# Hough sums moved between partitions by TensorE, images taken four and four, and a 3x3 convolution in 32x32 tiles

## The chip, the cores and the metric

The kernel runs on the 8 cores of one Trainium2 chip. Every core runs the same program on all eight images, with its own image first, and writes the result of its own image. A run's time is the device time in microseconds of the slowest core. The hardware profile is one execution, and its rows are of the slowest core, core 5. Engines in the rows: PE is TensorE (PEld its weight loads), DVE is VectorE, ACT is ScalarE, POOL is GpSimd, SP is SyncE; a q behind the name is that engine's sequencer.

## What is computed

The input x is 8 images of 128 channels and 32 x 32 pixels. The first layer is a Hough block, the second a Haar block with gates.

```python
y   = conv1x1(x, W_to, b_to)                              # 128 -> 32 channels
ht  = einsum('bcp,pq->bcq', relu(y), vote) / total        # vote: 1024 pixels x 2670 (rho, theta), of 0 and 1
z   = conv(ht, W_filt, 9 taps along rho) + b_filt
z   = relu(batchnorm(z, gamma_f, beta_f))                 # over all 8 images
iht = einsum('bcq,pq->bcp', z, vote) / W
h2  = conv3x3(concatenate([y, iht]), W_cat) + b_cat       # 64 -> 32 channels
yy  = conv1x1(h2, W_from, b_from)                         # 32 -> 128 channels
x1  = batchnorm(x + yy, gamma, beta)                      # over all 8 images
out = haar_block(x1)                                      # every core: its own image
```

`vote` is an input. The kernel uses its part that can be other than zero for these sizes, and looks at the rest of it to see that it is zero (the "pieces"); were it not, a branch on every engine would take a general path.

## The kernel before, in words

The eight images are two groups (g) of four (j). 32 channels of four images fill the 128 partitions: partition 32j + c holds channel c of image j. TensorE works through the program in this order, and every other engine has an order of its own, written by hand; semaphores connect them.

- `project_in` (L551): y for both groups, 32-column tiles of TensorE, one for each image; `transposes_r` (L566) puts relu(y) with pixels on partitions.
- `hough(c)` (L590): the sums for rows of rho with remainder c modulo 4, for both groups, in 32 matmuls; `vote_totals` (L605) gives the divisor.
- The sums stand with images on partitions and are wanted with the four remainders there. ScalarE and VectorE copy them to `ht` (L858, L1176), and SyncE's `move(c)` (L388) copies them to `htm` by 16 DMAs. VectorE and GpSimd multiply by `total` (L343), ScalarE rounds to `ht4` (L858), VectorE forms the remainder (`ht4_lo`, L1193).
- The convolution along rho (L661) is 9 matmuls for each image.
- `conv3` (L612) is the 3x3 convolution. Its input holds three row shifts of 32 channels on 96 partitions. For y these are made by 9 DMAs and copies (`img_y`, L337 and L858), for iht by 24 DMAs (`img_i`, L332). Four images run in four 32-column tiles. Its seven first steps for y stand ahead of the convolution along rho, the other five in the gaps of the batch norm's statistics and just behind.
- Back projection: `transposes` (L685), `back` (L703) with tiles of the transposed vote matrix (`tiles`, rounded on VectorE, L1189). ScalarE writes the result to `pad` (L875).
- Behind the back projection TensorE reads a flag and takes a branch (L328, L727), which jumps over the general path. Then come the iht part of the 3x3 convolution and `project_h2` (L802): three matmuls of rounded parts for each half image.
- VectorE adds the result to x (L1313), ScalarE sums its squares (L1043). Then the batch norm and the Haar block.

SyncE issues nearly all loads, in its own order, and waits there for the buffers to come free: x, the votes, the first tiles (L419) and the pieces of the rest (L414). `look(c)` (L1105) is VectorE's look at the low halves of the votes' words.

## Time and profile before

| | us |
|---|---|
| runs | 156.23, 156.94, 154.99 (median 156.23) |
| the profiled execution, its own time | 157.63 |
| its span on core 5, from the first to the last instruction | 155.8 |
| spans of the eight cores | 151.7 to 155.8 |

| engine | busy us | share | instructions |
|---|---|---|---|
| PE | 119.5 | 77% | 727 |
| PEld | 79.9 | 51% | 727 |
| DVE | 72.4 | 46% | 152 |
| ACT | 69.1 | 44% | 131 |
| POOL | 31.9 | 20% | 62 |

The queues moved 29.38 MB, 21.35 MB of it read from HBM. A row of the timeline reads: start, length, engine, line, operation, output<-inputs, sizes, count, and in brackets the idle time ahead of it with what ended it. A row of the groups reads: line, engine, operation, tiles, sizes, count | busy us, mean ns of one | idle us ahead, and what ended it. A row of a stretch reads: from:to, length, busy time of PE, PEld, DVE, ACT and POOL with counts, TensorE's granted clock (1.00 is 2.4 GHz, 0.50 is 1.2 GHz), the share of the DMA engines, GB/s.

### The profile page before, as it was taken

The page shows a single profiled execution, that of the slowest core. Times are in us where ns is not written, and L with a number is a line of the kernel's source. Part 1 is how long each engine was busy: PE and PEld are TensorE (multiplying, and loading weights), DVE is VectorE, ACT ScalarE, POOL GpSimd, SP SyncE. Part 2 cuts the span into 40 slices and gives each one's busy share as a digit, 9 for nine tenths or more (in the row PEclk, how much of TensorE's full clock was granted, in tenths as well). Part 3 has the DMA queues.
Part 4 walks back from the last instruction along what each step waited for, and adds up shares of the span by engine and source line. Part 5 has one row for each costly group of instructions (what it writes and reads, how often), then busy time and mean ns, then how long its engine had stood idle before and what let it go on. Part 6 is the DMA issues. An engine that isn't in the chain of part 4 may idle for free.

```text
span 155.8 us, 2015 instructions; the slowest of 8 cores (151.7 to 155.8 us)
## 1 busy us (share of the span) xinstructions
PE 119.5 (77%) x727; PEld 79.9 (51%) x727; DVE 72.4 (46%) x152; ACT 69.1 (44%) x131; POOL 31.9 (20%) x62
## 2 busy tenths in 40 slices
PE   0199999995059999989977799300999999999820
PEld 0044269994012499735856588200226538887610
DVE  0044389674006978753339361110017458832281
ACT  0033375895002278679343840310015589872140
POOL 6100017100006600000000050330831003047083
PEclk9999999999556999999997899955589999999995
DMA  4899999999989998899999989999900000000003
GB/s 21 279 342 312 333 328 326 229 210 217 224 190 203 220 254 326 191 240 224 223 390 312 341 264 231 227 246 249 219 29 2 0 0 0 0 6 0 0 0 135
DMA packets 9603, 29.38 MB, mean 189 GB/s; under 512 B 1893, under 2 KB 3277, under 8 KB 9229
## 3 DMA queue, kind: packets, MB, share of 16 engines
q1 hardware_dynamic: 8581, 26.28, 62.0%
q0 software_dynamic: 864, 2.79, 8.1%
q8 instruction: 8, 0.13, 0.4%
q10 hardware_dynamic: 144, 0.13, 0.2%
q14 instruction: 6, 0.05, 0.1%
HBM read 21.35 MB, written 0.52 MB: 140 GB/s over the span
## 4 chain that ended last, share of the span: by engine, by line
PE 46%; DMA 30%; issue 5%; SPq 5%; ACT 5%; POOL 4%; DVE 2%; POOLq 0%; ACTq 0%
PE bank L612 14%; DMA late_piece<-rest 11%; DMA img_y<-pad 11%; PE bank L661 8%; PE bank L802 8%; PE bank L551 6%; PE bank L560 6%; DMA img_i<-pad 5%; DMA X<-x 4%; SPq L332 3%; POOL img_y L337 2%; ACT late_piece L886 1%; SPq L414 1%; PE bank L822 1%; PE bank L837 1%
## 5 line engine op out<-in xcount | busy, mean ns | idle before, releaser
L703 PE MATMUL bank<-tiles,zT 120*128 120x512 f32 (+2 forms) x96 | 20.9, 378 | 1.1 <-DVE zT L1241 1.1
L612 PE MATMUL bank<-img_i,w 96*32 96x512 f32 x96 | 13.6, 717 | 10.2 <-issue 10.2
L703 PEld LDWEIGHTS bank<-tiles,zT 120*128 120x128 f32 x96 | 16.9, 205 | 5.1 <-DVE zT L1241 1.4
L612 PE MATMUL bank<-img_y,w 96*32 96x512 f32 x96 | 13.7, 705 | 7.5 <-DMA img_y<-pad 7.5
L551 PE MATMUL bank<-X,wto 128*32 128x512 f32 x32 | 11.8, 723 | 7.1 <-DMA X<-x 7.1
L590 PE MATMUL bank<-ring,rT 128*128 128x180 f32 (+4 forms) x128 | 14.8, 276 | 0.0
L590 PEld LDWEIGHTS bank<-ring,rT 128*128 128x128 f32 x128 | 14.5, 191 | 0.2 <-issue 0.2
L612 PEld LDWEIGHTS bank<-img_i,w 96*32 96x32 f32 x96 | 3.5, 128 | 18.5 <-issue 18.5
L1043 ACT ACTIVATE devs<-X,small 128x512 f32<-128x512 f32 x16 | 11.3, 710 | 3.5 <-DVE X L1313 1.9
L661 PEld LDWEIGHTS bank<-ht,w_rho_r 128*128 128x128 f32 x72 | 12.0, 188 | 0.9 <-issue 0.8
L661 PE MATMUL bank<-ht,w_rho_r 128*128 128x360 f32 (+1 forms) x72 | 12.3, 331 | 0.0
L1313 DVE SCALAR_TENSOR_TENSOR X<-bank,vec,X 128x512 f32<-128x512 f32 x16 | 11.2, 748 | 2.4 <-PE bank L802 2.4
L332 POOL DMA_DIRECT2D img_i<-pad x8 | 4.2, 528 | 39.2 <-ACT pad L875 39.2
L802 PE MATMUL bank<-h,wfrom_r 128*128 128x512 f32 x48 | 11.9, 400 | 0.0
L802 PEld LDWEIGHTS bank<-h,wfrom_r 128*128 128x128 f32 x48 | 8.8, 188 | 4.4 <-issue 2.5
L858 ACT ACTIVATE ht<-htm 128x360 fp32r<-128x360 f32 x8 | 3.9, 499 | 15.2 <-DVE htm L343 15.2
L612 PEld LDWEIGHTS bank<-img_y,w 96*32 96x32 f32 x96 | 3.2, 125 | 14.1 <-issue 14.0
L886 ACT ACTIVATE late_piece<-late_piece 128x1040 f32<-128x1040 f32 x8 | 8.5, 1066 | 2.9 <-DMA late_piece<-rest 2.9
L343 POOL TENSOR_TENSOR htm<-htm,total 128x360 f32<-128x360 f32 x4 | 4.8, 1236 | 20.3 <-DMA htm<-ht 20.3
L551 PEld LDWEIGHTS bank<-X,wto 128*32 128x32 f32 x32 | 2.8, 125 | 11.7 <-issue 10.4
L560 PE MATMUL bank<-h,wfrom_r 128*128 128x512 f32 x31 | 8.8, 413 | 0.0
L1322 DVE SCALAR_TENSOR_TENSOR h<-bank,vec,h 128x512 fp32r<-128x512 f32 x3 | 2.3, 751 | 13.6 <-ACT h L1034 13.6
(163 smaller groups left out, 177.9 us busy)
## 6 DMA issues: line engine op xcount, KB each, us to landing
late_piece<-rest SPq DMA_DIRECT2D x11, 520.0 KB, 12.5
X<-x SPq DMA_DIRECT2D x8, 512.0 KB, 9.5
img_i<-pad SPq DMA_DIRECT2D x16, 136.0 KB, 6.8
back_piece<-rest SPq DMA_DIRECT2D x4, 520.0 KB, 14.4
tiles_in<-votet SPq DMA_DIRECT2D x1, 1920.0 KB, 14.1
img_y<-pad POOLq DMA_DIRECT2D x6, 272.0 KB, 11.1
raw<-votec SPq DMA_DIRECT2D x4, 360.0 KB, 14.0
htm<-ht SPq DMA_DIRECT2D x16, 90.0 KB, 5.3
```

The lines of the kernel that those rows point to most:

```text
L332: return queue.dma_start(image[CW * dy:CW * dy + CW, J * g + j, :, :].rearrange("p r c -> p (r c)"), pad[CW * j:CW * j + CW, g, dy:dy + HH ...
L343: ops.tensor_tensor(htm[:, b, :], htm[:, b, :], total[:, 0:SEG], ALU.mult).then_inc(sem(done), 1)
L551: mm = nc.tensor.matmul(bank[2 * g + h][CW * j:CW * j + CW, :], wto[:, :], X[:, J * g + j, 512 * h:512 * h + 512], start=True, stop=True, ...
L560: nc.tensor.matmul(o, weights, data, start=True, stop=True)
L590: mm = nc.tensor.matmul(bank[o + g][:, cols[k]], rT[:, l, k, g, :], votes_of(ring, c, k), start=(k == 0 and l == 0), stop=(k == KP - 1 and ...
L612: mm = nc.tensor.matmul(bank[6 - 2 * g + h][CW * j:CW * j + CW, :], w3[:, part, dx, :], img[0:3 * CW, J * g + j, 16 * h:16 * h + 16, dx:dx ...
L661: mm = nc.tensor.matmul(bank[b % 4][:, c0:c0 + n], w_rho_r[:, wl, s, :], ht4[:, hl, b, ZSEG - n:ZSEG], start=first, stop=(s == 2 and hl == 1))
L703: mm = nc.tensor.matmul(bank[banks + r][:, a * BR * BC:b * BR * BC], zT[0:WROWS, g, n, l, t, :, :].rearrange("p j c -> p (j c)"), tiles[0: ...
L802: mm = nc.tensor.matmul(bank[i % 4][:, :], wfrom_r[:, wl, j, :], h2[:, hl, g, h, :], start=(n == 0), stop=(n == 2))
L886: nc.scalar.activation(pieces[SLOTS[i]][:, :], pieces[SLOTS[i]][:, :], ACT.Abs, accum_out=rest[:, NCH + i:NCH + i + 1]).then_inc(sem("rest ...
L1043: nc.scalar.activation(devs[:, i % 2, :], X[:, J * (t // 2) + j, 512 * (t % 2):512 * (t % 2) + 512], ACT.Square, bias=small[:, 20:21], acc ...
L1313: V.scalar_tensor_tensor(v, bank[i % 4][:, :], vec[:, V_BFROM:V_BFROM + 1], v, ALU.add, ALU.add, accum_out=vsum[:, i:i + 1]).then_inc(sem( ...
```

## The change

- SyncE loads four images, then the votes, then the other four. TensorE does `project_in` and the Hough sums of group 0 in full (all four remainders), then the totals, then `project_in` of group 1, then the convolution along rho for group 0, then the sums of group 1 and their convolution.
- The 16 DMAs of `move` are gone. `spread(g)` multiplies 32x32 blocks of the identity by blocks of `ht`, in 16 tiles of 32 rows and 32 columns of TensorE, into four banks of PSUM. VectorE multiplies those by `total`.
- The 3x3 convolution reads `pad` and a second padded image `pad_i` directly: for each of the 9 taps, 16 matmuls of 32x32 tiles (four images by four half images of pixels). The 33 DMAs and the copies that made the shifted images are gone. All nine taps for y now stand behind the convolution along rho.
- The projection of h2 is one unrounded matmul of 32 rows for each half image, four at a time, in place of three of 128 rows. VectorE and ScalarE then take 1024 columns in one instruction, not 512.
- TensorE's flag and branch stand behind the iht part of the 3x3 convolution.
- `look` takes two halves against each other in one pass; on VectorE a piece's look takes two pieces at a time. The buffers of the pieces are other ones, so SyncE's waits are too.

```diff
-SLOTS = (0, 1, 2, 3, 0, 4, 5, 1, 2, 3, 6, 7, 0, 1, 2)
...
+HOUGH_BANKS = (0, 1, 4, 5)
+TOTAL_BANK, ZAGG_BANK = 6, 3
+Z_BANKS = (2, 3, 2, 3, 2, 3, 0, 1)
...
+SLOTS = (0, 1, 2, 5, 3, 4, 0, 1, 2, 5, 3, 6, 7, 8, 9)
+ACT_LOOKS = (0, 1, 2, 5, 6, 7, 10)
+DVE_LOOKS = ((3, 4), (8, 9), (11, 12), (13, 14))
...
+Y_FIRST, Y_STATS, Y_LAST = 2, (1, 1), 3
...
-            def move(c):
-                sp.wait_ge(sem("ht_act"), c + 1)
-                sp.wait_ge(sem("ht_dve"), c + 1)
-                for j in range(J):
-                    sp.dma_start(htm_by_j[CW * c:CW * c + CW, :, j, :], ht[c // 2][CW * j:CW * j + CW, c % 2, :, :]) \
-                        .then_inc(sem("htm_in"), 16)
...
+            for b in range(J, B):
+                sp.dma_start(X[:, b, :], ins["x"][b]).then_inc(sem(f"x_in{b}"), 16)
...
+            for i in range(3):
+                load_piece(i)
+            sp.dma_start(w3[:, :, :, :], ins["w3"]).then_inc(sem("w3_in"), 16)
+            sp.dma_start(wfrom[:, :], ins["wfrom_t"]).then_inc(sem("wfrom_in"), 16)
+            for c in range(NCH):
+                for half in range(2):
+                    wait_rounded(sp, c, half)
+            sp.wait_ge(sem("looked"), NCH)
             load_tiles(0)
...
+            load_piece(3)
+            sp.wait_ge(sem("rT_ps"), 4)
+            load_piece(4)
+            load_piece(5)
...
+            sp.wait_ge(sem("hough_ps"), G * NCH)
             load_tiles(1)
             load_tiles(2)
...
+            for i in range(6, 11):
+                load_piece(i)
+            sp.wait_ge(sem("z_ps"), B)
+            for i in range(11, NPIECE):
+                load_piece(i)
...
+            def spread(g):
+                pe.wait_ge(sem("ht_act"), 2 * g + 2)
+                pe.wait_ge(sem("ht_dve"), 2 * g + 2)
+                for j in range(J):
+                    for t in range(RB):
+                        mm = nc.tensor.matmul(bank[HOUGH_BANKS[j]][CW * t:CW * t + CW, 0:SEG],
+                                              ident[CW * j:CW * j + CW, CW * j:CW * j + CW], ht[CW * j:CW * j + CW, t, :],
+                                              start=True, stop=True, tile_position=(CW * j, CW * t), skip_group_check=True)
+                    mm.then_inc(sem("spread_ps"), 1)
...
+                if b in (0, 1):
+                    pe.wait_ge(sem("y_sb"), 3 + b)
+                elif b < 6:
+                    pe.wait_ge(sem("z_sb"), b - 1)
...
+            def conv_step(part, image, tap):
+                dy, dx = tap // 3, tap % 3
+                for q in range(NQT):
+                    g, h = q // 2, q % 2
+                    for j in range(J):
+                        mm = nc.tensor.matmul(bank[4 + j][CW * q:CW * q + CW, :], w3[CW * j:CW * j + CW, part, tap, :],
+                                              image[CW * j:CW * j + CW, g, HP * h + dy:HP * h + dy + HP, dx:dx + WW],
+                                              start=(part == 0 and tap == 0), stop=(part == 1 and tap == 8),
+                                              tile_position=(CW * j, CW * q), skip_group_check=True)
+                return mm
...
+            transposes_r(0)
+            for t in range(RB):
+                hough(0, t)
+            vote_totals()
+            project_in(1, [(j, h) for h in range(2) for j in range(J)])
+            spread(0)
+            pe.wait_ge(sem("w_rho_r"), 2)
+            rho_conv(0)
+            rho_conv(1)
+            pe.wait_ge(sem("total_ok"), 1)
+            transposes_r(1)
+            rho_conv(2)
+            rho_conv(3)
+            for t in range(RB):
+                hough(1, t)
+            spread(1)
+            for b in range(J, B):
+                rho_conv(b)
...
+            pe.wait_ge(sem("ht_norm"), B)
+            conv_y(Y_FIRST)
...
+            pe.wait_ge(sem("iht_sb"), 3)
+            pe.wait_ge(sem("iht_dve"), 1)
+            for tap in range(9):
+                mm = conv_step(1, pad_i, tap)
+            mm.then_inc(sem("h2_ps"), 1)
             flag = flag_of(pe)
             with pe.If(flag != 0):
...
+            pe.wait_ge(sem("wfrom_in"), 16)
+            pe.wait_ge(sem("h2_act"), 1)
+            warm = lambda n: keep_clock(n, bank[0][:, :], rT[:, 0, 0, 0, :], rT[:, 0, 0:2, :, :].rearrange("p k g m -> p (k g m)"))
+            for j in range(J):
+                o = 4 * (j % 2)
+                if j == 1:
+                    pe.wait_ge(sem("h2_act"), 2)
+                    pe.wait_ge(sem("h2_dve"), 2)
+                if j >= 2:
+                    pe.wait_ge(sem("v_sb"), 2 * j - 2)
+                for q in range(NQT):
+                    mm = nc.tensor.matmul(bank[o + q][:, :], wfrom[CW * q:CW * q + CW, :], h2[CW * q:CW * q + CW, j, :],
+                                          start=True, stop=True, tile_position=(CW * q, 0))
+                mm.then_inc(sem("yy_ps"), 1)
+            for n in (6, 7):
+                pe.wait_ge(sem("v_sb"), n)
+                warm(WARM_V)
...
+            ht_norm(0)
+            dve.wait_ge(sem("w_rho_r"), 1)
+            V.tensor_tensor(w_rho_r[:, 1, :, :], w_rho[:, :, :], w_rho_r[:, 0, :, :].bitcast(F32),
+                            ALU.subtract).then_inc(sem("w_rho_r"), 1)
+            ht_norm(1)
+            ht4_lo(0)
+            ht4_lo(1)
+            relu_y(2)
+            relu_y(3)
+            ht_norm(2)
+            ht_norm(3)
+            ht4_lo(2)
+            ht4_lo(3)
+            rT_lo(2)
+            rT_lo(3)
+            look(3)
+            for b in range(J):
+                z_stats(b)
+            ht_dve(1, 1)
+            look_at_pieces()
+            ht_dve(1, 3)
+            ht_norm(J)
+            for b in range(J + 1, B):
+                ht_norm(b)
+                ht4_lo(b - 1)
+            ht4_lo(B - 1)
+            round_tiles(0)
...
+            for i in range(B):
+                v = v_of(i).rearrange("p (h n) -> p h n", h=2)
+                o = 4 * (i // 2 % 2) + 2 * (i % 2)
+                dve.wait_ge(sem("yy_ps"), i // 2 + 1)
+                V.scalar_tensor_tensor(v, psum[:, o:o + 2, :], vec[:, V_BFROM:V_BFROM + 1], v,
+                                       ALU.add, ALU.add, accum_out=vsum[:, i:i + 1]).then_inc(sem("v_sb"), 1)
```

On VectorE, from group 1's part of the Hough stage on: `L1096` is the copy of sums to `ht`, `L1100` the multiplication by `total`, `L1105` `ht4_lo`, `L1084` `rT_lo`, `L1049` `look`, `L1125` the look at two pieces. Before (there `L1176`, `L343`, `L1193`, `L1105`):

```order
L1105 TENSOR_REDUCE rest_94<-raw_60 128x1 [waits votes_in2_1,votes_in2_0]
L1181 TENSOR_TENSOR w_rho_r_84<-w_rho_82,w_rho_r_84 128x384 [waits w_rho_r]
L1176 COPY ht1_73<-bank1 128x360 [waits hough_ps,votes_r_act,w_rho_r]
L1105 TENSOR_REDUCE rest_94<-raw_60 128x1 [waits votes_in3_1,votes_in3_0]
L1170 STREAM_TRANSPOSE totalT_71<-bank4 128x384 [waits total_ps]
```

Now:

```order
L1105 TENSOR_TENSOR ht4_52<-htm_53,ht4_52 128x360 [waits ht4_hi] x2
L1084 TENSOR_TENSOR rT_50<-psum,rT_50 128x4x128 [waits rT_hi] x2
L1049 SCALAR_TENSOR_TENSOR z_55,rest_83<-raw_57 128x735 [waits votes_in3_1,votes_in3_0]
L1110 BN_STATS zst_76<-z_55 128x6 [waits z_sb] x4
L1096 COPY ht_63<-psum 128x360 [waits hough_ps]
L1125 SCALAR_TENSOR_TENSOR raw_piece_103,rest_83<-raw_piece_103,image_piece3_101 128x1040 [waits piece_in3,piece_in5]
L1096 COPY ht_63<-psum 128x360 [waits hough_ps]
L1100 TENSOR_TENSOR htm_53<-psum,total_73 128x360 [waits spread_ps] x2
```

The last `look` now stands behind the transposes of group 1, and a look at two pieces between the two last copies to `ht`.

On SyncE, the loads from the end of x and the votes on (`L405` tiles, `L400` pieces). Before:

```order
L388 DMA htm<-ht_73 32x2x360 x3
L419 DMA tiles_in<-votet 120x4096
L414 DMA late_piece_61<-rest 128x1040 [waits looked,htm_in,votes_r_act]
L414 DMA late_piece_62<-rest 128x1040
L414 DMA late_piece_63<-rest 128x1040
```

Now:

```order
L410 DMA wfrom<-wfrom_t 128x128
L405 DMA tiles_first_in<-votet 120x4096 [waits votes_r_act,votes_r_dve,looked]
L400 DMA raw_piece<-rest 128x1040
L400 DMA image_piece_101<-rest 128x1040 [waits rT_ps]
L400 DMA image_piece_102<-rest 128x1040
L405 DMA tiles_later_in<-votet 120x2816 [waits hough_ps]
```

The first tiles now wait for the last `look`; the two pieces that VectorE looks at come behind them.

On TensorE, behind the back projection. Before, the flag stands ahead of the iht part (`L612`):

```order
L703 MATMUL bank<-tiles,zT 128x512
L703 MATMUL bank<-tiles,zT 128x128
L328 TENSOR_LOAD inexact [waits checked_all]
L727 COMPARE_AND_BRANCH
...
L612 MATMUL bank<-img_i,w_85 32x512 [waits iht_img0_pool,iht_img0_sp]
```

Now it stands behind it (`L592`), ahead of the projection of h2 (`L772`), with the general path left out:

```order
L592 MATMUL psum<-pad_i,w_95 32x512 [waits iht_dve,iht_sb]
L592 MATMUL psum<-pad_i,w_95 32x512 x143
L333 TENSOR_LOAD inexact [waits checked_all]
L703 COMPARE_AND_BRANCH
...
L772 MATMUL psum<-h_64,wfrom 128x512 [waits h2_act,wfrom_in]
L772 MATMUL psum<-h_64,wfrom 128x512 x3
```

The 144 matmuls of the iht part have moved ahead of the flag, and the 16 of the projection follow the branch.

## Rows read from the trace of the kernel before

**Rows 1.** Span of the slowest core, with its mean granted clock.
```profile
core 5: 155.8 us, clock 0.900
```

**Rows 2.** The chain that ended last, share of the span by line.
```profile
PE 46%; DMA 30%; issue 5%; SPq 5%; ACT 5%; POOL 4%; DVE 2%; POOLq 0%; ACTq 0%
```

**Rows 3.** Timeline of TensorE, stage by stage.
```profile
21.61 10.98 PE L590 MATMUL bank<-ring,rT 128*128 128x240 f32 x96
...
44.62 8.59 PE L612 MATMUL bank<-img_y,w 96*32 96x512 f32 x56 [7.46 <-DMA img_y<-pad]
53.14 12.34 PE L661 MATMUL bank<-ht,w_rho_r 128*128 128x420 f32 x72
...
73.05 3.99 PE L703 MATMUL bank<-tiles,zT 120*128 120x512 f32 x16
...
82.64 1.37 PE L685 MATMUL bank<-ident,z 128*120 128x128 f32 x8 [1.98 <-DVE zT L1241]
...
89.27 9.47 PE L703 MATMUL bank<-tiles,zT 120*128 120x512 f32 x48 [1.12 <-DVE zT L1241]
108.90 8.01 PE L612 MATMUL bank<-img_i,w 96*32 96x512 f32 x48 [10.16 <-issue]
...
119.82 2.78 PE L612 MATMUL bank<-img_i,w 96*32 96x512 f32 x24
...
133.90 4.81 PE L560 MATMUL bank<-h,wfrom_r 128*128 128x512 f32 x20
138.55 1.96 PE L822 MATMUL bank<-X,fus 128*128 128x128 f32 x16
```

**Rows 4.** TensorE's branch at L727, on core 5 and on core 4.
```profile
L727 PEldq COMPARE_BRANCH  x1: 8868/8868/8868, 99.9 to 99.9; - x1
...
L727 PEldq COMPARE_BRANCH  x1: 4888/4888/4888, 100.2 to 100.2; - x1
```

**Rows 5.** Timeline of ScalarE and VectorE around loads, and the sum after the last v.
```profile
29.04 0.78 ACT L858 ACTIVATE ring<-raw 128x690 fp32r<-128x690 f32 x1 [0.60 <-DMA raw<-votec]
29.84 0.52 ACT L858 ACTIVATE w_rho_r<-w_rho 128x384 fp32r<-128x384 f32 x1
...
73.22 1.63 DVE L1189 CAST tiles<-tiles_in 120x2816 fp32r<-120x2816 f32 x1 [0.28 <-DMA tiles_in<-votet]
...
79.07 1.50 DVE L1189 CAST tiles<-tiles_in 120x2560 fp32r<-120x2560 f32 x1 [3.62 <-DMA tiles_in<-votet]
...
134.89 0.17 DVE L1333 TENSOR_REDUCE small<-vsum 128x1 f32<-128x16 f32 x1
```

**Rows 6.** DMA issues: output<-input, engine, count, KB of one, us to landing.
```profile
tiles_in<-votet SPq DMA_DIRECT2D x1, 1920.0 KB, 14.1
...
tiles_in<-votet SPq DMA_DIRECT2D x1, 1200.0 KB, 17.0
...
wto<-wto_t SPq DMA_DIRECT2D x1, 16.0 KB, 2.1
```

**Rows 7.** Stretches of core 5.
```profile
37.20:44.60 7.40, 0.00 (x0) 0.01 (x1) 0.59 (x2) 0.01 (x1) 0.00 (x0) 0.64 1.01 212
44.60:49.40 4.80, 4.78 (x24) 1.34 (x28) 1.31 (x2) 0.50 (x1) 1.19 (x2) 0.50 0.88 198
...
79.50:90.00 10.50, 7.40 (x34) 5.93 (x33) 5.99 (x7) 6.94 (x14) 0.00 (x0) 0.84 0.99 349
```

**Rows 8.** Groups of VectorE and ScalarE, by line.
```profile
L1313 DVE SCALAR_TENSOR_TENSOR X<-bank,vec,X 128x512 f32<-128x512 f32 x16 | 11.2, 748 | 2.4 <-PE bank L802 2.4
...
L1246 DVE TENSOR_REDUCE rest<-late_piece 128x1 f32<-128x1040 f32 x3 | 3.7, 1236 | 5.0 <-DMA late_piece<-rest 5.0
...
L1132 DVE TENSOR_SCALAR r_sb<-bank,vec 128x512 f32<-128x512 f32 x4 | 3.0, 751 | 4.8 <-PE bank L551 4.6
...
L1176 DVE COPY ht<-bank 128x360 f32<-128x360 f32 x4 | 2.1, 530 | 3.2 <-PE bank L590 3.2
...
L1105 DVE TENSOR_REDUCE rest<-raw 128x1 f32<-128x1470 uint16 (+1 forms) x4 | 6.7, 1668 | 0.0
```

More of the change, by code:

```diff
@@ L595, in vote_totals @@
             def vote_totals():
                 pe.wait_ge(sem("consts"), 1)
-                for c in range(NCH):
-                    for half in range(2):
-                        wait_rounded(pe, c, half)
                 for k in range(KP):
@@ new lines, in _, with conv_y @@
+            spread(0)
[11 more added lines that the diff above has]
+                rho_conv(b)
+            y_steps = iter(range(9))
+            def conv_y(n):
+                for _ in range(n):
+                    conv_step(0, pad, next(y_steps))
@@ L806, in _ @@
-            conv3_iht(0)
-            pe.wait_ge(sem("wfrom_r"), 2)
-            for t in range(1, 4):
-                conv3_iht(t)
-                project_h2(t - 1)
-            project_h2(3)
-            keep_clock(WARM_NORM, bank[5][:, :], wfrom_r[:, 0, 0, :], h2[:, 0, 0, 0, :])
+                for tap in range(9):
+                    conv_step(0, pad, tap)
+                pe.wait_ge(sem("any_pad"), 4)
+                for tap in range(9):
+                    mm = conv_step(1, pad_i, tap)
@@ L903, in _ @@
+            z_out(0)
+            ht4_hi(2)
             rT_hi(2)
             rT_hi(3)
[L905 to L914 removed]
@@ new lines, in _ @@
+            relu_y(0)
+            relu_y(1)
+            round_votes(*ROUND_DVE[0])
+            rT_lo(0)
+            rT_lo(1)
+            for c, half in ROUND_DVE[1:]:
+                round_votes(c, half)
+            look(0)
+            ht_dve(0, 1)
+            look(1)
+            look(2)
+            ht_dve(0, 3)
+            dve.wait_ge(sem("consts"), 1)
+            dve.wait_ge(sem("total_ps"), 1)
+            link(V.transpose(totalT[:, :], bank[TOTAL_BANK][:, 0:TOTCOLS]))
+            link(V.tensor_scalar(tot_col[:, :], totalT[:, ::32], 1.0, None, ALU.max))
```

711 lines of the change are left out of this document (276 added, 435 removed).

## The prediction

> **What bounds the kernel now.** I read the spans, then the chain of waits, then TensorE's timeline, and at each idle stretch what the other engines and the loads did. The profiled execution took 157.63 us, with a span of 155.8 on core 5 [rows 1], 0.9% above the median of 156.23; my sums are against this execution. TensorE holds 46% of the chain and DMA 30% [rows 2]. The timeline [rows 3] says where the rest is. The Hough sums run without a gap from 21.6 to 37.2. Then TensorE idles 7.5 us for `img_y`, the DMA engines all busy and the clock falling, and the next 4.8 us run at 0.50, the 1.2 GHz level [rows 7]. The convolution along rho ends at 65.5. The back projection runs from 73.05 to 89.27+9.47 = 98.74, with stalls of 1.98 and 1.12. Then come 10.16 us of idle ahead of the iht part. The row calls that "issue"; the sequencer's row names it: the branch of L727 took 8.87 us, 4.89 on core 4 [rows 4]. The last v is summed at 134.89 [rows 5], and 20.9 us of batch norm and Haar work follow.
>
> **Until the convolution along rho is done: before 65.5, after 72.1, so +6.6.** It no longer waits for `img_y` or 16 `move` DMAs, but much is strung behind the last load. x and the votes are the same bytes in another order; the last vote was used at 29.04 and what followed it at 29.84 [rows 5], so X7 is there at 29.7. Then:
> - `project_in` of its two halves, each four concurrent matmuls of 512 columns as a step of `conv3` is (24 rows in 2.78 us, eight a step: 0.9 [rows 3]): 31.6. `spread(0)` stands behind it on TensorE: 0.7, to 32.3.
> - VectorE: five operations of 360 columns at 0.45 to 0.53 and a relu of 0.75 [rows 8], ScalarE's pad copy 0.7: 36.2. Two images' convolution along rho (12.34/8 = 1.54 each [rows 3]) stand ahead of the transposes, 1.4: 40.7. Low clock after 4 us of idle adds 1.5: before, 4.8 us ran at half speed after 7.5 us idle, a loss of 2.4 [rows 7]; bounds 0 and 2.4.
> - ScalarE's and VectorE's pieces of `rT`, `z` and `ht4` stand ahead of the last `look`: +4.3 at 0.5 to 0.7 each [rows 8], with a `look` of one pass, 46.5. SyncE holds the first tiles until that look. They are 1920 KB. The 1200 KB tiles took 79.07-73.22 = 5.85 us to arrive once alone [rows 5, 6], so 9.4; then two pieces of 520 KB at 349 GB/s [rows 7], 2.8; issue and latency 2 (a 16 KB load landed in 2.1 [rows 6]): 60.7.
> - VectorE's look at these pieces stands **between the two last copies of Hough sums**. TensorE has finished those sums at 52.9 (42.2, the two other images of group 0 along rho, 3.1, and half of the Hough sums, 14.8/2 with 96 rows in 10.98 [rows 3]) and idles for about 9.5 us. The look takes 1.24 [rows 8], the copy 0.53, `spread`, `total` and the rounding 2: 64.4. Four images along rho, 6.2, at first at the low clock, +1.5: 72.1.
>
> **Statistics of z: +3.3.** Before, five steps of `conv3` filled the gaps from 65.5 to 73.05, 7.5 us. Now all nine taps for y stand there. A tap is 16 matmuls of 32 rows and 32 columns. Four of 32 columns run together in 0.9 a step; the rows show nothing of 16. Bounds: 0.87, if all 16 overlap, and 3.5, if four do. I take 0.87, since the column tiles that the rows show overlap in full. Before, 4.5 of the 7.5 were steps and 3.0 the chain of statistics and transposes; now 9 × 0.87 = 7.8 and 3.0: 10.8, so the back projection starts at 82.9.
>
> **Back projection: 25.6 becomes 21.3.** The tiles landed at 60, so the 3.1 us of stalls [rows 3] go, and the low clock around 84 (0.84 mean [rows 7]) costs 1.2: ends at 104.2.
>
> **The gap: 10.16 becomes 1.0.** The iht part needs `pad_i` alone: no DMA and no branch. Starts 105.2. Nine taps at 0.87 and the start, 8.0: 113.2. The branch now stands behind them. Its work has not gone: the target's code is fetched, and TensorE can only run behind it. One tap's matmuls are queued ahead, so +0.5 for the flag, +4 for the fetch, -0.9: 116.8. Bounds for the fetch: 2.1, a 16 KB load on quiet queues [rows 6], and 8.87 [rows 4]. The queues are quieter by then than at 99, so I take less than core 4's 4.89.
> The Trainium skill ("Runtime: NRT & Kernel Launch", section "Instruction fetch mechanics") has a taken branch to code outside the held window wait for a DMA fetch before going on; by that rule too the wait stays wherever the branch stands, and the trace agrees with 8.87 and 4.89.
>
> **Projection: 134.9 becomes 127.8.** Before, three matmuls, part of the iht steps and the sums ran from 116.8. Now the first projection takes 1.1 (117.9), four one-row-tile matmuls at once, and then VectorE sets the pace: eight sums of 1024 columns at 1.24, as a 1040-column look [rows 8]: 9.9.
>
> **Tail: 20.9 becomes 23.3.** ScalarE's last square is twice as long, +0.4. Before, 20 matmuls kept TensorE busy from 133.9 to 138.55 [rows 3]; now six do, with 4.5 us idle, and the Haar part may run low: +2, between 0 (the clock holds) and 4 (not quite twice the 2.4 lost in [rows 7], for a stretch twice as long).
>
> Sum: 127.8 + 23.3 = 151.1 of span against 155.8, -4.7. Own time 157.63-4.7 = 152.9, and by 156.23/157.63 a median of **151.6 us**.
>
> **The rivals.**
> 1. *The loads come early and the clock holds.* Tiles and pieces at 349 GB/s or more [rows 7] come in 7.9 us, not 12.2 (-4.3), the two terms of 1.5 for the low clock fall away (-3), and the tail holds (-2): 142.3; with a fetch of 2.1 too, 140.4. For it: those 349 GB/s, with 0.99 of the DMA share. Against: the tile loads' own 5.85 for 1200 KB, 205 GB/s [rows 5, 6]. Chance 0.30.
> 2. *The tiles do not run 16 at a time.* If eight do, a tap takes 1.74 and the two parts of `conv3` cost 18 × 0.87 = 15.7 more, less 1.3 where the branch's fetch and the chain of statistics cover some of it: 166. It decides from a tap of 1.3 us, where 18 × 0.43 puts the time over 159. For it: 32 issues a tap where eight stood. Against: nothing in the rows shows row tiles overlapping or not. 0.12.
> 3. *They overlap in part.* Midway between 16 and eight at a time a tap takes 1.3, 18 taps +7.7: 159. For it: a tap issues 32 matmuls and weight loads where a step issued eight, and every step takes 0.9 [rows 3], no less. Against: nothing that the rows show. 0.08. The Trainium skill ("TensorE: Matmul & The Clock Gate", Part 3 on packing small matmuls) gives 16 such tiles 10.6 times the speed of one, not 16 times; an estimate from it is 16 × 0.87/10.6 = 1.31 a tap, which is this case, and no row here shows it.
> 4. *Branch and tail both bad.* The fetch takes 8.87 with nothing over it (+4.9) and the tail runs low (+2 and more): 159 to 160. 0.05.
> That the change does not do what it says (the DMAs taken out and other ones in their place) is out: in SyncE's order loads follow on loads.
>
> **How the numbers follow.** My forecast has 0.45, its own range 147 to 156 from fetch (-2 to +4.9), clock (-3 to +1) and tail (-2 to +2), not all at once. About what a measurement of this kernel can tell from no change is 2%: 153.1 and 159.4. Of the forecast, two thirds is below 153.1 (0.30) and a third within 2%. Rival 1 is all faster: 0.30. Rival 2 is all slower, 3 and 4 half each. Faster 0.60, same 0.22, slower 0.18. The range 140 to 160 leaves out rival 2 and the best of rival 1.
>
> **What would show it.** Right: TensorE idle for some 9 us behind the Hough sums of group 1, ended by VectorE's copy of `ht`, and that copy behind a look that waited for `piece_in`; `look(3)` ending about 46, the first tiles landing about 57; taps of 0.87 in the rows of L592; the iht part about 1 us behind the last matmul of L665; a COMPARE_BRANCH of L703 of some 4 us with TensorE idle behind it; sums of 1.24 back to back. Wrong: a tap over 1.3; the first tiles landing by 50; a short branch; or a wait in the projection for `h`, ScalarE being late next if VectorE is not. What would turn the sign is the tap alone, or all of fetch, tail and tile loads at their long ends together.

## The result, and the profile after

The changed kernel takes 163.61 us (median of 10 runs, 162.9 to 164.3) against 156.69 before: 1.0455 times as long, 95% interval 1.0409 to 1.0500. It is slower, where 151.6 was predicted with a range of 140 to 160. Some executions of a kernel are slower, with the cores of one die at a lower clock (157.4 us beside 151.3 to 152.0 in one kernel below), so medians here are over all runs of a kernel and ratios over the others alone. The profiled execution took 164.13 us. Its cores, with their mean granted clock:

```profile
core 0: 162.3 us, clock 0.828
...
core 7: 155.8 us, clock 0.877
```

The fastest core is 6.5 us ahead of the slowest, where before it was 4.1. TensorE's timeline on core 0 (start, length, count, and in brackets the idle time ahead with what ended it), to be read against [rows 3]:

```profile
16.92 10.73 PE L539 MATMUL psum<-ring,rT 128*128 128x240 f32 x52 [1.31 <-ACT rT L822]
...
40.23 5.40 PE L581 MATMUL psum<-ht,w_rho_r 128*128 128x420 f32 x18 [4.11 <-ACT pad L833]
...
49.75 7.32 PE L539 MATMUL psum<-ring,rT 128*128 128x240 f32 x64
68.00 1.51 PE L551 MATMUL psum<-ht,ident 32*32 32x360 f32 x32 [10.93 <-DVE ht L1096]
70.60 8.59 PE L581 MATMUL psum<-ht,w_rho_r 128*128 128x420 f32 x36 [1.09 <-ACT ht L822]
79.12 2.37 PE L592 MATMUL psum<-pad,w 32*32 32x512 f32 x64
...
84.62 4.47 PE L592 MATMUL psum<-pad,w 32*32 32x512 f32 x128
...
90.42 3.14 PE L592 MATMUL psum<-pad,w 32*32 32x512 f32 x64
93.49 3.94 PE L665 MATMUL psum<-tiles_first,zT 120*128 120x512 f32 x16
...
114.95 9.74 PE L592 MATMUL psum<-pad_i,w 32*32 32x512 f32 x288 [0.88 <-DVE pad_i L1212]
127.96 3.80 PE L772 MATMUL psum<-h,wfrom 32*128 32x512 f32 x16 [3.27 <-issue]
```

Three places hold the time. First, the Hough sums of group 0: 52 matmuls in 10.73 us at the lower level of the clock, where before 96 of the same took 10.98 [rows 3]. Second, 10.93 us of idle ahead of `spread(1)` (L551), the one stall in which the timeline names VectorE's copy (L1096). Third, the taps: each of a tap's 16 matmuls shows as two rows, so 64 rows are two taps. Then 2.37 us is 1.18 a tap, 4.47 is 1.12, and 288 rows in 9.74 are 1.08. The two last taps for y, at 90.42, took 3.14 us, some 0.8 more than the two first; other traces show idle time at that place (1.50 and 0.32 us in two of them) that the rows call "issue", and its cause is open. What answers the 10.16 us of idle before is now 0.88 ahead of the iht part and 3.27 behind it, where the branch stands.

VectorE's timeline shows what the copy stood behind:

```profile
53.53 0.53 DVE L1096 COPY ht<-psum 128x360 f32<-128x360 f32 x1 [0.84 <-PE psum L539]
66.16 1.24 DVE L1125 SCALAR_TENSOR_TENSOR raw_piece<-raw_piece,image_piece 128x1040 uint32<-128x1040 uint32 x1 [12.10 <-DMA image_piece<-rest]
...
67.33 0.53 DVE L1096 COPY ht<-psum 128x360 f32<-128x360 f32 x1
```

VectorE waited 12.10 us for a piece, looked at it for 1.24, and only then copied the sums that TensorE had had ready since 57.07. And the DMA issues say that the first tiles, ahead of those pieces in the queue, took 12.9 us to land:

```profile
tiles_first_in<-votet SPq DMA_DIRECT2D x1, 1920.0 KB, 12.9
```

The same stretch on two cores, core 0 and then core 7 (busy PE, PEld, DVE, ACT, POOL with counts, the granted clock, DMA share, GB/s):

```profile
16.00:32.00 16.00, 14.69 (x96) 14.20 (x100) 5.44 (x12) 5.21 (x9) 0.00 (x0) 0.55 1.00 329
```

```profile
16.00:32.00 16.00, 13.20 (x144) 8.97 (x144) 7.60 (x18) 4.70 (x8) 0.00 (x0) 1.00 0.99 333
```

Core 7 had the clock at 1.00 throughout and issued 144 matmuls; core 0 had it at 0.55 and issued 96. Both run the same program. Of the eight cores, six fell to 1.2 GHz at 16.5 to 19.3 us and came back at 31 to 35; cores 2 and 7, the two shortest, did not fall. What the early fall costs, and what it does not explain, stands in core 7's own rows:

```profile
44.03 0.92 DVE L1049 SCALAR_TENSOR_TENSOR z<-raw 128x735 uint16<-128x735 uint16 x1
...
61.52 1.52 PE L551 MATMUL psum<-ht,ident 32*32 32x360 f32 x32 [10.18 <-DVE ht L1096]
64.13 8.83 PE L581 MATMUL psum<-ht,w_rho_r 128*128 128x420 f32 x36 [1.09 <-ACT ht L822]
```

Its last look at the votes is over at 45.0 and not 50.7, and its convolution along rho at 72.96 and not 79.19. But the stall is there all the same, 10.18 us long.

### The profile page after: what moved, and what is told of

It is laid out like the page before. It is cut to its first block, busy times and chain, and to the rows that moved or that the text cites. A ratio compares the mean times of both kernels' runs of the same rounds, so it can differ in the third digit from the quotient of the medians.

```text
span 162.3 us, 2743 instructions; the slowest of 8 cores (155.8 to 162.3 us)
## 1 busy us (share of the span) xinstructions
PE 122.0 (75%) x1147; PEld 86.5 (53%) x1147; DVE 64.1 (39%) x146; ACT 54.9 (34%) x101; POOL 18.4 (11%) x47
## 4 chain that ended last, share of the span: by engine, by line
PE 54%; DMA 13%; DVE 12%; ACT 8%; issue 7%; POOL 2%; SPq 1%; POOLq 0%; DVEq 0%; ACTq 0%
PE psum L665 12%; PE psum L592 11%; DMA image_piece<-rest 9%; PE psum L539 8%; PE psum L581 7%; PE psum L504 5%; DMA X<-x 5%; ACT devs L998 2%; PE psum L786 2%; PE psum L513 2%; PE psum L651 2%; PE psum L551 1%; ACT ht L822 1%; DVE tiles_first L1115 1%; PE psum L772 1%
## 5 line engine op out<-in xcount | busy, mean ns | idle before, releaser
L539 PE MATMUL psum<-ring,rT 128*128 128x180 f32 (+4 forms) x128 | 21.0, 341 | 1.7 <-ACT rT L822 1.3
L539 PEld LDWEIGHTS psum<-ring,rT 128*128 128x128 f32 x128 | 20.4, 254 | 2.2 <-ACT rT L822 1.5
L581 PE MATMUL psum<-ht,w_rho_r 128*128 128x360 f32 (+1 forms) x72 | 17.5, 412 | 5.3 <-ACT pad L833 4.1
L581 PEld LDWEIGHTS psum<-ht,w_rho_r 128*128 128x128 f32 x72 | 16.3, 252 | 7.6 <-issue 4.7
L665 PE MATMUL psum<-tiles_later,zT 120*128 120x512 f32 (+2 forms) x64 | 11.6, 335 | 0.0
L772 PE MATMUL psum<-h,wfrom 32*128 32x512 f32 x32 | 7.9, 1108 | 4.7 <-issue 3.3
L504 PE MATMUL psum<-X,wto 128*32 128x512 f32 x32 | 9.6, 774 | 2.4 <-DMA X<-x 2.4
L1284 DVE SCALAR_TENSOR_TENSOR X<-psum,vec,X 128x1024 f32<-128x1024 f32 x8 | 9.8, 1280 | 4.0 <-PE psum L772 4.0
L592 PE MATMUL psum<-pad,w 32*32 32x512 f32 x288 | 11.1, 599 | 0.0
L551 PE MATMUL psum<-ht,ident 32*32 32x360 f32 x64 | 2.4, 637 | 10.9 <-DVE ht L1096 10.9
L665 PEld LDWEIGHTS psum<-tiles_later,zT 120*128 120x128 f32 x64 | 9.8, 189 | 1.4
L592 PE MATMUL psum<-pad_i,w 32*32 32x512 f32 x288 | 9.7, 596 | 0.9 <-DVE pad_i L1212 0.9
L1105 DVE TENSOR_TENSOR ht<-htm,ht 128x360 fp32r<-128x360 f32 x8 | 4.2, 530 | 11.2 <-ACT ht L822 10.9
L592 PEld LDWEIGHTS psum<-pad_i,w 32*32 32x32 f32 x288 | 5.9, 103 | 3.9 <-ACT pad_i L839 1.0
L772 PEld LDWEIGHTS psum<-h,wfrom 32*128 32x128 f32 x32 | 2.3, 312 | 9.7 <-issue 5.1
(168 smaller groups left out, 164.3 us busy)
## 6 DMA issues: line engine op xcount, KB each, us to landing
tiles_first_in<-votet SPq DMA_DIRECT2D x1, 1920.0 KB, 12.9
```

The costliest lines, as they stand in the source:

```text
L504: mm = nc.tensor.matmul(bank[2 * g + h][CW * j:CW * j + CW, :], wto[:, :], X[:, J * g + j, 512 * h:512 * h + 512], start=True, stop=True, ...
L539: mm = nc.tensor.matmul(bank[HOUGH_BANKS[t]][:, a * NTH:b * NTH], rT[:, l, k, g, :], votes_of(ring, t, k), start=(k == 0 and l == 0), stop ...
L581: mm = nc.tensor.matmul(o[:, c0:c0 + n], w_rho_r[:, wl, s, :], ht4[:, hl, b, ZSEG - n:ZSEG], start=first, stop=(s == 2 and hl == 1))
L592: mm = nc.tensor.matmul(bank[4 + j][CW * q:CW * q + CW, :], w3[CW * j:CW * j + CW, part, tap, :], image[CW * j:CW * j + CW, g, HP * h + dy ...
L665: return nc.tensor.matmul(bank[banks + r][:, a * BR * BC:b * BR * BC], zT[0:WROWS, g, n, l, t, :, :].rearrange("p j c -> p (j c)"), tiles_ ...
L772: mm = nc.tensor.matmul(bank[o + q][:, :], wfrom[CW * q:CW * q + CW, :], h2[CW * q:CW * q + CW, j, :], start=True, stop=True, tile_positio ...
```

## The experiments

Each is an edit of the changed kernel unless it says otherwise; a kernel's median is given beside that of the kernel before on the same chip. That median was 156.5 to 157.7 from chip to chip, so between kernels of different chips the ratios say more than the medians, and a difference of 1 us says little. The theory: TensorE is held by VectorE's queue, whose look waits for a load that SyncE could issue only after `look(3)` (A). Rivals: the loads alone set the end, or the early fall of the clock is all of it.

**The look behind the copy.**

```diff
             ht_dve(1, 1)
-            look_at_pieces()
             ht_dve(1, 3)
...
             round_tiles(0)
+            look_at_pieces()
             for b in range(J, B - 1):
```

> VectorE's first look at two pieces stands behind the rounding of the first tiles, not between the two last copies of Hough sums. Theory A, the loss is VectorE's queue: TensorE idled 10.9 us for a copy that stood behind a look that stood behind a load. Then the idle goes, spread(1) starts at about 57.5 in place of 68.0, the clock does not fall at 58.6 and the convolution along rho of group 1 saves 1.5 more: about 12 us less than the changed kernel, 151.5 us. Theory B, the loads set the end: the first tiles land at 63.6 and the later ones at 74.2 and 80.1 whatever VectorE does, so the stall turns up again ahead of the back projection (its first tiles must be rounded, 2.3 us, and so must the later ones): 157 to 160 us. Theory C, the clock is the whole loss (0.5 from 17.6 to 34.7): the stall goes but under 3 us is won, 160 us and more.

Measured: 162.25 us (before 156.54; ratio 1.038, 1.024 to 1.051). Theory A said 151.5 and is off. The stall at `spread` went, as it said: the idle is 0.72. But most of it was given back elsewhere, 8.65 us of it in one place:

```profile
55.62 0.90 PE L551 MATMUL psum<-ht,ident 32*32 32x360 f32 x32 [0.72 <-DVE ht L1096]
...
85.45 1.96 PE L651 MATMUL psum<-ident,z 128*120 128x128 f32 x8 [8.65 <-ACT z L930]
```

ScalarE's timeline of this run says why:

```profile
81.31 1.07 ACT L854 ACTIVATE image_piece<-image_piece 128x1040 f32<-128x1040 f32 x1 [11.20 <-DMA image_piece<-rest]
...
83.68 0.19 ACT L923 ACTIVATE small<-small 128x1 f32<-128x1 f32 x1
```

The square root of the statistics (L923) stands in ScalarE's queue behind two looks, and the first of them waited 11.20 us for a piece that landed at 81.3. By its number the run is theory C's (under 3 us won, 160 and more), and the slowest core is again one of those whose clock fell early, here cores 0 and 4 alone. The trace decides for B's mechanism, as the time came back as a wait for a load, though in another place than B named: not the rounding of tiles but the next small operation queued behind a look. Moving one victim of a late load uncovers the next.

**The last look at the votes early**, which lets SyncE issue the tiles early.

```diff
             look(2)
+            look(3)
             ht_dve(0, 3)
...
             rT_lo(3)
-            look(3)
             for b in range(J):
```

> VectorE's last look at the votes stands behind look(2), in idle time of VectorE at 25.6 to 31.0, not behind the transposes of group 1. SyncE can then issue the first tiles when the votes are rounded, at about 28 in place of 50.8. Theory A, the hold of SyncE by the last look is the origin of the stall: the tiles land at 45 or before. The two pieces need the transposes of group 1 (46.5) only for the second; they land at about 50, before VectorE comes to them at 53.5, and the stall of 10.9 us falls to under 1: about 151.5 us, as e1. Theory B, the loads at that place are slow because all engines' traffic meets: tiles at 1920 KB still take 13 us, but from 34 on, so it makes no difference to the end. Theory C, the clock is the loss: 160 us and more.

Measured: 153.31 us (before 156.54; ratio 0.980, 0.971 to 0.989). That is 10.3 under the changed kernel's median, from one line moved into idle time of VectorE. Theory A's 151.5 is missed by 1.8; the slowest core of this run, core 7, was one of four whose clock had fallen early:

```profile
57.94 0.90 PE L551 MATMUL psum<-ht,ident 32*32 32x360 f32 x32 [0.71 <-DVE ht L1096]
59.93 6.29 PE L581 MATMUL psum<-ht,w_rho_r 128*128 128x420 f32 x36 [1.09 <-ACT ht L822]
```

The stall is gone and with it the low clock behind it: four images along rho take 6.29 us, not 8.59. The tiles did not land faster (18.8 us from issue), but SyncE issued them at 28.2 and not 50.8. The origin of the loss is the hold of SyncE, as theory A says.

**The gap ahead of the Hough sums filled.**

```diff
             transposes_r(0)
+            keep_clock(WARM_HOUGH, bank[TOTAL_BANK][:, 0:TOTCOLS], ones[:, :], ones[:, 0:1].to_broadcast([128, TOTCOLS]))
             for t in range(RB):
```

`WARM_HOUGH` is 3.

> Three matmuls of ones stand between the transposes and the Hough sums of group 0, where TensorE idled 1.3 us ahead of a stretch that six of eight cores ran at 0.5 from about 17 to 34. Theory A: that fall was made by idle or thin work of TensorE just before 17; with the gap filled the clock stays at 1.0 on all cores, the Hough sums of group 0 take 8.0 and not 13.8 us, and 4 to 5 us go: 159 us. Theory B: the gap has nothing to do with it (cores 2 and 7 had the same gap and kept the clock); the fall is due to the narrow matmuls of project_in or to what came with the start: no change, 163 to 165 us.

Measured: 161.12 us (before 156.54; ratio 1.033, 1.024 to 1.042). No core's clock fell at 17, and the stretch of the slowest core, core 5, reads:

```profile
16.00:32.00 16.00, 14.22 (x139) 9.54 (x147) 7.04 (x16) 4.80 (x9) 0.00 (x0) 1.00 1.00 327
```

Theory A for the cause, but 2.5 us by the medians where 4 to 5 were expected. TensorE began the sums of group 1 at 46.29 and not 49.75, 3.5 earlier, and the stall behind them was 11.44 us, where core 0 of the changed kernel had 10.93:

```profile
65.05 1.52 PE L551 MATMUL psum<-ht,ident 32*32 32x360 f32 x32 [11.44 <-DVE ht L1097]
```

**One matmul of ones at the start, not four.** (`WARM_START` 4 to 1.)

> One matmul of ones at the start in place of four. Theory A: the early matmuls raised the clock at about 4 to 5 us and the fall at 17 comes from that early rise, as it must be earned again; before, without them, it rose at 11.5 and held to 39. Then the clock rises at about 10, project_in of group 0 ends up to 2 us later, but the Hough sums run at 1.0: 160 us. Theory B: the fall is due to the thin work between 6 and 17: the clock is then low until the Hough sums have run for some while: 163 to 166 us.

Measured: 164.00 us (before 156.54; ratio 1.053, 1.042 to 1.065). Neither theory in full. Two cores, 0 and 4, still fell at 17.6 and 18.5, the other six held. Since the slowest core sets the time and was one that fell (161.7 of span), nothing is won. With four matmuls six cores fell, in the run with the look moved back only two. With the same program up to there, 18 of 40 cores fell in the five traces that have four matmuls at the start and the gap unfilled (6, 2, 4, 2 and 4 of eight). In the seven traces with the gap filled none of 56 did. So that work in the gap prevents the fall is shown; what decides it from core to core, with the same program, stays open.

**Both edits together.**

> Both edits that won alone: look(3) in VectorE's idle time (it gave 10.3 us) and three matmuls of ones in the gap ahead of the Hough sums of group 0 (2.5 us by the median, the early fall of the clock gone on all cores). Theory A, the two causes are apart (SyncE's hold and the clock): the gains add, 153.3 less 2 to 5: 149 to 151 us, and faster than before by 3 to 5%. Theory B, they are one (what is won early is given back to the loads, whose order sets the end): no better than the early look alone, 153 us.

Measured: 151.83 us (before 157.67; ratio 0.960, 0.953 to 0.968). By the medians 1.5 us of the 2 to 5 that were to be added, between the theories. But this was another chip, on which the kernel before took 1.1 us more: the ratio went from 0.980 to 0.960, which is 3 us and theory A's range. The intervals do not overlap (0.971 to 0.989 and 0.953 to 0.968), so that something was added is shown, and how much lies between 1.5 and 3. In this trace TensorE idles 2.84 us ahead of the transposes of z, and ScalarE's wait for the piece is back in small:

```profile
76.57 1.79 PE L652 MATMUL psum<-ident,z 128*120 128x128 f32 x8 [2.84 <-ACT z L931]
```

```profile
72.39 1.07 ACT L855 ACTIVATE image_piece<-image_piece 128x1040 f32<-128x1040 f32 x1 [5.59 <-DMA image_piece<-rest]
```

**The price of a tap.** Six blocks of nine extra taps in the changed kernel. The block in the kernel's own order:

```diff
+            for tap in range(9):
+                for q in range(NQT):
+                    for j in range(J):
+                        nc.tensor.matmul(*bench_tile(j, q, tap, 512), **bench_args(j, q, tap))
```

> The changed kernel, with six blocks of nine extra taps ahead of the iht part, into banks that are free: 1) 16 tiles of 512 columns in the kernel's order, 2) the same with 256 columns, 3) 512 columns with the row tile in the outer loop, 4) four tiles, one row of tiles, 5) four tiles, one column of tiles, 6) eight tiles. In the trace a tap of the kernel took 1.08 us at full clock, not 0.87. Theory A, issue sets it (32 loads and 32 matmuls a tap, 1.08/32 = 34 ns a pair): 9.7 us for block 1, the same for block 2 with half the columns, 9.7 for block 3, and eight tiles go down to the 0.87 that two passes of 512 columns take (7.8 us). Theory B, the array sets it (tiles overlap, but each later one starts some ns behind): block 2 takes near half of block 1 (5 us), block 6 about 0.97 a tap. Rival 3's view, a part of the tiles does not overlap: block 3 differs from block 1 and block 5, one column of tiles, takes up to 4 x 0.87 a tap. It is longer by the sum of the blocks, some 45 us.

The first row of each block in TensorE's timeline, one after the other (the blocks are L707, L711, L715, L718, L721, L725, and the kernel's own part L592):

```profile
113.10 9.31 PE L707 MATMUL psum<-pad_i,w 32*32 32x512 f32 x279 [0.88 <-DVE pad_i L1240]
121.82 0.46 PE L711 MATMUL psum<-pad_i,w 32*32 32x256 f32 x5
...
128.33 0.74 PE L715 MATMUL psum<-pad_i,w 32*32 32x512 f32 x7
...
138.17 0.59 PE L718 MATMUL psum<-pad_i,w 32*32 32x512 f32 x1
...
148.36 1.07 PE L721 MATMUL psum<-pad_i,w 32*32 32x512 f32 x3
...
157.87 0.65 PE L725 MATMUL psum<-pad_i,w 32*32 32x512 f32 x7
...
165.79 0.69 PE L592 MATMUL psum<-pad_i,w 32*32 32x512 f32 x7
```

From start to start, over nine: 16 tiles 0.97 us a tap, the same with 256 columns 0.72, with the other loop outside 1.09, eight tiles 0.88. Start to start leaves out the end of a block, which runs beside the next: from its first start to its last end block 1 takes 9.74 us, as the kernel's own iht part does, so the 0.97 here and the 1.08 there are one speed. Sixteen tiles cost 0.1 us a tap more than eight, and eight no more than the forecast's 0.87. Tiles do overlap, row tiles too: the block with one column of tiles, four row tiles, took 9.51 us, 1.06 a tap, at a granted clock of 0.81, where a tap without overlap was to take up to 3.5.

Half the columns take 0.72/0.97 = 74% of the time, which is neither theory's number (100% or about 50%). An estimate from that: 0.72/32 = 22 ns an issue is the floor at 256 columns, and at 512 columns issue and array are near one another; no run separates them. In the two blocks of four tiles the granted clock fell on every core (on this one it was 0.67 and 0.81 over them), so they give no price at the upper level. Core 6, where it fell last, had 0.95 over the first of the two, and its nine taps took 7.26 us there, 0.81 each. Rival 3's cause, tiles that do not overlap, is out by the eight and by the column.

The Trainium skill ("TensorE: Matmul & The Clock Gate", Part 3 on packing small matmuls) had given, as an estimate from its factor of 10.6, 1.31 a tap; here 16 × 0.87/1.08 is 13 times in the kernel's own nine taps for iht, so for this stream of taps the measurement decides against that figure.

**TensorE without its branch**, on the kernel with both edits: flag, branch and general path left out on TensorE alone (the path is not taken here).

> The kernel with both edits, without TensorE's flag, branch and general path (the other engines keep theirs; the path is not taken with these inputs). Theory A, the fetch of the branch's target is what TensorE waits for behind the iht part (2.95 to 3.6 us idle in the four traces): the first projection starts 0.9 us behind the iht part in place of 3, as it waits for ScalarE's h2, and the clock falls less: 2.5 to 4 us under the kernel with both edits. Theory B, h2 is what is waited for and the branch lies beside it: under 1 us.

Measured: 149.03 us against 151.83 with it (before 157.67; ratio 0.943, 0.935 to 0.952). 2.8 us, theory A:

```profile
114.54 2.00 PE L714 MATMUL psum<-h,wfrom 32*128 32x512 f32 x16 [0.87 <-ACT h L892]
```

With the branch, in the run before:

```profile
115.79 3.80 PE L773 MATMUL psum<-h,wfrom 32*128 32x512 f32 x16 [3.17 <-issue]
```

The idle is 0.87 for ScalarE's h, not 3.17, and the 16 matmuls take 2.00 and not 3.80, as the clock has not fallen. By the changed kernel's own row, the branch took 3.6 us on core 0 (3.3 to 3.9 over the eight cores), where before it took 8.87 and 4.89 [rows 4]:

```profile
L703 PEldq COMPARE_BRANCH  x1: 3615/3615/3615, 124.2 to 124.2; - x1
```

**More keep-clock matmuls ahead of the Haar block**, on the kernel with both edits.

```diff
             for n in (6, 7):
                 pe.wait_ge(sem("v_sb"), n)
                 warm(WARM_V)
+            pe.wait_ge(sem("v_sb"), B)
+            warm(6)
```

`WARM_V` goes from 3 to 6.

> The kernel with both edits and 18 instead of 6 matmuls that keep the clock, between the last sums of v and the Haar block. Theory A, the tail runs low since TensorE is idle for some 3.7 us ahead of it (16 matmuls of L786 took 3.4 us, before 1.96): 1.5 to 3 us less than with both edits alone. Theory B, the fall at 123 to 127 comes from the branch and from the thin projections that VectorE paces, and the clock is back too late: no gain, or up to 1 us lost as the matmuls stand in the way.

Measured: 150.05 us against 151.83 (before 157.67; ratio 0.949, 0.941 to 0.957): 1.8 us, theory A. The first Haar matmuls take 2.04 us, near the 1.96 from before the change [rows 3]:

```profile
125.16 4.39 PE L513 MATMUL psum<-rT 128*128 128x512 f32 x18 [0.35 <-DVE X L1287]
131.05 2.04 PE L789 MATMUL psum<-X,fus 128*128 128x128 f32 x16 [1.50 <-DVE X L1309]
```

and not the 3.48 of the run with both edits alone:

```profile
131.38 3.48 PE L787 MATMUL psum<-X,fus 128*128 128x128 f32 x16 [3.71 <-DVE X L1307]
```

**ScalarE's two looks behind the square root**, on top of the early look, the filled gap and the keep-clock matmuls, with TensorE's branch in its place (`LOOKS_STATS` 2 to 0, `BACK_LOOKS` (4,) to (1, 1, 4)).

> On top of the early look(3), the filled gap and the 18 keep-clock matmuls: ScalarE's two looks that stood ahead of the square root of the statistics stand behind the first copies of zT. With both edits TensorE had idled 2.6 to 3.1 us there (ended by ScalarE's z), since the pieces land at 72.4 and 73.7. Theory A, loads still set this place through ScalarE's queue: the square root is taken at about 69.5, the back projection starts 3 to 4 us earlier and 3 us are won: 147 us. Theory B, the tiles behind them are late too (they landed at 64.5 and 71.3) and the taps for y fill TensorE till 76: 1 us or nothing.

Measured: 146.61 us (before 156.96; ratio 0.932, 0.927 to 0.937). 3.4 us by the medians and 2.7 by the ratios, theory A: the idle ahead of the transposes is gone.

```profile
57.08 6.28 PE L581 MATMUL psum<-ht,w_rho_r 128*128 128x420 f32 x36 [1.09 <-ACT ht L825]
...
73.63 1.04 PE L652 MATMUL psum<-ident,z 128*120 128x128 f32 x8
```

**Other banks for the first two images along rho**, on top of that, and alone.

```diff
-Z_BANKS = (2, 3, 2, 3, 2, 3, 0, 1)
+Z_BANKS = (0, 1, 2, 3, 2, 3, 0, 1)
```

with the waits for `y_sb` moved to images 2 and 3, and a wait for `z_sb` ahead of the sums of group 1.

> On top of that: the first two images along rho write to banks 0 and 1, which are free once the sums are multiplied, and not to 2 and 3, which hold y of group 1 until ScalarE has copied it; TensorE had idled 4.1 us there in every trace. Theory A: they start 2.5 us earlier, the clock does not fall at 36, and 2.5 to 4 us are won. Theory B: what is won is given back at the first tiles and pieces, which land at 46 to 50 and are rounded at 60, well ahead of their use, so this gives nothing back; but the votes' sums of group 1 wait for z now, up to 1 us lost: 1.5 us won.

> The same change of banks made alone in the changed kernel, where the last look at the votes still stands behind the transposes of group 1 and SyncE holds the tiles for it. Theory A (the hold sets the time): transposes, look and so the loads all come 2.5 to 4 us earlier and the stall moves with them as a whole: 2.5 to 4 us won, 160 us. Theory B: the loads are bound by what the DMA queues carry by then, and the stall only gets longer: under 1 us won.

Measured, on top: 148.29 us (before 156.96; ratio 0.946, 0.940 to 0.952), **slower** than without by 1.7, which neither theory allowed. It starts 2.8 us earlier, as wanted, and arrives at VectorE's look before the piece does:

```profile
52.58 1.51 PE L553 MATMUL psum<-ht,ident 32*32 32x360 f32 x32 [3.32 <-DVE ht L1101]
55.19 8.96 PE L583 MATMUL psum<-ht,w_rho_r 128*128 128x420 f32 x36 [1.09 <-ACT ht L827]
```

The stall is the one of the changed kernel in small, and its second price is the larger: the clock falls at 50 to 54 on all cores, and the convolution takes 8.96 and not 6.28. Alone: 159.91 us (157.88 to 160.32, 4 runs) beside 156.96 before, 3.7 under the changed kernel's median, theory A: where the last look holds SyncE, all that comes ahead of it comes earlier as a whole. On this run's slowest core the look ended at 46.5 and the stall stayed, 10.21 us long:

```profile
63.05 1.51 PE L553 MATMUL psum<-ht,ident 32*32 32x360 f32 x32 [10.21 <-DVE ht L1098]
```

**All of it, with VectorE's look behind the rounding too.**

> The kernel with the new banks, where the stall was back in small (TensorE idled 3.3 us for a copy of VectorE behind a look at a piece that landed at 50.65, and the clock fell at 51 on all cores), with VectorE's look at those pieces behind the rounding of the first tiles. Theory A, the copy behind the look is the mechanism wherever it stands: the idle goes, the clock holds through the convolution along rho of group 1 (6.3 and not 9.0 us), and the time is 4 to 5 us under that kernel: 143.5 us. Theory B, the loads are the bound by now (the first tiles at 48.4, the later ones at 59 and 65): the stall moves to the rounding of the tiles or to the back projection: 146 to 148 us.

Measured: 146.46 us (before 157.17; ratio 0.932, 0.922 to 0.941). Theory B. The look moved again uncovered the next in line: VectorE rounds the tiles (2.29 us) and looks (1.24) ahead of the statistics, TensorE waits for these 2.34 us, and the clock falls at 63.6 to 66.6 on every core:

```profile
53.15 7.70 PE L583 MATMUL psum<-ht,w_rho_r 128*128 128x420 f32 x36 [1.08 <-ACT ht L827]
...
65.49 0.35 PE L640 MATMUL psum<-small,same_ch 128*128 128x1 f32 x2 [2.34 <-DVE small L1190]
...
67.64 5.48 PE L594 MATMUL psum<-pad,w 32*32 32x512 f32 x128
```

Four taps take 5.48 and not 4.47. The start along rho is 4 us earlier than with the looks back, the back projection 0.5. Of the rest some 1.4 went ahead of this wait: the clock of core 0, the slowest, and of three others fell at 51.1 to 52.9 for some 3 us, where TensorE idled 0.72 and 1.08 us, and the convolution takes 7.70, where theory A had it at 6.3. The two best kernels, 146.61 and 146.46, are the same within their runs; both beat the kernel before by 7%.

## Why the prediction was wrong

By its own steps, on core 0 of the changed kernel against the sum:

| until, or stretch | forecast us | measured us |
|---|---|---|
| group 1 done along rho | 72.1 | 79.2 |
| statistics of z and taps for y | 10.8 | 14.3 |
| back projection | 21.3 | 20.6 |
| gap ahead of the iht part | 1.0 | 0.9 |
| iht part and branch | 11.6 | 13.0 |
| first projection to last v | 11.0 | 12.1 |
| tail | 23.3 | 22.2 |
| span | 151.1 | 162.3 |

The mechanism was the forecast one nearly everywhere: the copy behind the look (idle 10.93, forecast 9.5), `look(3)` holding SyncE, the gap closed, the branch uncovered, sums of v at 1.28. The sign turned on sizes, and on one thing that the sum did not have.

1. **The step "until the convolution along rho is done" failed first.** It took TensorE's Hough rate of before for granted and set a low clock only behind idle stretches of 4 us and more. `look(3)` ended at 50.7 and not 46.5. The sums of group 0 ran at half clock on six cores, behind 1.3 us of idle; filling that brought it back on all eight. This is 4.2 us of the miss, and the run with the gap filled showed its cause, with the sums of group 1 starting 3.5 us earlier. The 0.55 of core 0 over the stretch is the row that I had no term for. On core 7, whose clock held, the look ended at 45.0 and this whole step at 73.0, against 72.1 forecast, so without the early fall the step would have been right within 1 us, by luck in part: its terms up to the look were 1.5 us too long, and those behind it 2.4 too short.
2. **The tile loads were mis-sized.** 9.4 us was scaled from a 1200 KB load, with 2 for issue and latency; measured 12.9 from issue to landing, 13.3 in two other runs. With the pieces behind, 1.3 us more than the sum. The low clock behind the stall cost 0.9 more than the 1.5 allowed (8.59 for four images), `spread` at the low clock and the wait for the rounding 0.7. Three sums of the working are off as well, each by little: 1040 KB at 349 GB/s are 3.0 us and not 2.8, tiles and pieces together 8.5 and not rival 1's 7.9, and the terms for the end of group 1's sums give 52.6 and not 52.9.
3. **The tap was mis-sized**, taken at its lower bound 0.87 because column tiles overlap in full. It is 1.08 to 1.18: with the start +1.7 us for iht, and for y 11.1 against 7.8, of which some 0.8 is the unexplained time in the two last taps. The measured tap lies midway between the forecast's and rival 3's 1.3, and rival 3 had 0.08. Its reason was tiles that do not overlap, and eight of them do. The bounds were 0.87 and 3.5, and the lowest end is a poor middle.
4. **The branch** was right within 0.3 (4 for the fetch forecast, 3.6 measured; 2.8 by taking it out), the tail 1.1 too long, the back projection 0.7 too long. The stretch from the first projection to the last v was 1.1 too short: its first matmuls ran at the low clock (3.80 us for 16 rows, 2.00 in the run without the branch).

The terms together make 11.2 us: 7.1 until the convolution is done, 5.0 for the taps, 1.1 for the projection, less 2.1 for branch, tail and back projection, and 0.1 of small ones. The range's upper end of 160 took rivals one at a time; what happened was the forecast's mechanism with 5.0 of rival 3's 7.7 us and an early fall of the clock that none of the cases held. What the rivals said: rival 1, loads in 7.9 us and the clock held, was wrong on both. Rival 2 is out by the eight tiles. Rival 4 is out by the branch's 3.6 us.

Open is what decides the early fall of the clock from core to core, what the two last taps for y wait for, and how much of what a tap takes over 0.87 us is issue and how much the array.

## What to carry to other kernels

Where a queue holds a small operation that the critical engine needs behind a check that waits for a load, the load's time is on the path, however quick the check; ask of each such wait what is queued behind it, on every engine, and what holds the load's issue. Moving one victim uncovers the next (the look, the square root, the statistics), so remove the hold at its origin: one look moved into idle time gave 10.3 us, and moving the other look behind the copy alone 1.4. A stall can cost twice, in idle (3.3 us with the other banks) and in the lower clock behind it (2.7 us there), so starting something earlier can lose time if it then waits. And a price read from four column tiles does not hold for sixteen tiles.

## What the runs showed of the hardware

- The granted clock of one program is not the same on each core: 1.2 GHz from about 17 to 34 us on six cores, 2.4 GHz on two, with the same work. Over five traces of that program 18 of 40 cores fell; with the 1.3 us of idle filled, none of 56 over seven traces.
- In blocks of nine taps, from start to start, sixteen 32x32 tiles of 512 columns take 0.97 us a tap, eight take 0.88, sixteen with 256 columns 0.72. To its last end a block of sixteen takes 9.74 us, 1.08 a tap.
- TensorE's branch over the general path took 3.3 to 3.9 us on the eight cores where the queues were quiet (4 GB/s from 124 to 128 us on core 0), and 4.9 to 8.9 before, where they were busy (235 GB/s from 99 to 105 on core 5). That the queues make the difference was not tested.
- 1920 KB of tiles issued on empty queues, with other loads right behind, took 12.9 to 13.3 us to land, 144 to 149 KB a us; in those 12.9 us the queues moved 191 GB/s. Issued at 28.2 us, with other loads still under way, they took 18.8.
